# The own mask moved out of the gathered records into packed bits

### Which function is being tuned?

```python
def reference(x, adj, ...):            # x 4096x128 f32, adj 4096x4096 int32
    a = (adj == 1)                     # layer 0: mean over the neighbours
    agg = einsum('ij,jf->if', a, x) / a.sum(1)
    x = layernorm(x + agg @ W0.T + b0)
    Wh = x @ W1                        # layer 1: graph attention
    e = leaky_relu((Wh @ a1)[:, None] + (Wh @ a2)[None, :], 0.2)
    e = where(adj > 0, e, -9e15)
    x = layernorm(x + elu(softmax(e, axis=1) @ Wh))
```

### What was edited?

The record loses its first 512 words (own mask). In their place: ScalarE's pass over the own groups, which found the reached nodes, now covers all four tiles of a group and writes its bytes to two alternating buffers; VectorE packs four nodes to a byte from them (`pack`), SyncE stores 64 KB a group to a DRAM scratch `edge_bits`, and GpSimd gathers 512 bytes a node from there, one more indirect DMA a chunk, in rounds 0 to 8 (`edges_of`). VectorE shifts and masks those words just before the chunk's scores (`chunk_mask`).

```diff
-REC = OWN + F + N
+REC = F + N
+EDGE_BIT = 3
+WORDS = OWN // 4
+def edges_of(r):
+    return [2 * r, 2 * r + 1] if r < 3 else [r + 3] if r + 3 < LEAST else []
...
 # SyncE, load()
-                        sp.wait_ge(reach_ready, (i - IN_SLOTS + 1) * ACT_REACH)
-                        sp.wait_ge(reach_end_ready, i - IN_SLOTS + 1)
+                        sp.wait_ge(reach_ready, (i - IN_SLOTS + 1) * NB)
...
+                for i, q in enumerate(OWN_ORDER[:-1]):
+                    sp.wait_ge(packed_ready, i + 1)
+                    sp.dma_start(edge_bits[q * P:(q + 1) * P, :], packed[:, i]).then_inc(edges_stored, 16)
...
 # GpSimd
+            def gather_edges(k):
+                if k == 0:
+                    pool.wait_ge(edges_stored, 16 * (NQ - 1))
+                    pool.wait_ge(edge_index_ready, 1)
+                if k >= LEAST:
+                    pool.wait_ge(mask_ready, OT + k - LEAST + 1)
...
+                pool.indirect_dma_start(edge_rows[:, k % LEAST], None, edge_bits[:, :], where, bounds_check=N // NB - 1,
+                                        oob_is_err=False).then_inc(edges_landed[k % LEAST], 16)
...
                 for c in there(sums_of(r), count):
                     chain(c)
+                for c in edges_of(r):
+                    gather_edges(c)
                 if r < count and r + REC_SLOTS < LEAST:
                     gather(r + REC_SLOTS)
...
 # ScalarE, find_reached(i)
-                for b in range(ACT_REACH):
-                    nc.scalar.activation(junk[:, b], own_in[:, i % IN_SLOTS, b], ACT.Relu,
+                if i >= 2:
+                    act.wait_ge(packed_ready, i - 1)
+                for b in range(ACT_REACH if i == NQ - 2 else NB):
+                    nc.scalar.activation(edges[:, i % 2, b].bitcast(F8), own_in[:, i % IN_SLOTS, b], ACT.Relu, scale=EDGE, saturate=False,
                                          accum_out=reach[:, (q - 1) * NB + b:(q - 1) * NB + b + 1]).then_inc(reach_ready, 1)
...
+            def own_edges(i):
+                act.wait_ge(own_landed[i % IN_SLOTS], 16 * (i // IN_SLOTS + 1))
+                act.wait_ge(packed_ready, i - 1)
+                nc.scalar.activation(edges[:, i % 2].rearrange("p b i -> p (b i)").bitcast(F8),
...
 # VectorE
+            def pack(i):
+                words = edge_words[:, i % 2]
+                dve.wait_ge(reach_ready, (i + 1) * NB)
+                for b in range(NB):
+                    picked = ONE_EACH << (EDGE_BIT + b)
+                    if b == 0:
+                        nc.vector.tensor_scalar(packed[:, i], words[:, 0], picked, None, ALU.bitwise_and).then_inc(packed_part, 1)
+                    else:
+                        dve.wait_ge(packed_part, i * (NB - 1) + b)
+                        nc.vector.scalar_tensor_tensor(packed[:, i], words[:, b], picked, packed[:, i], ALU.bitwise_and,
+                                                       ALU.bitwise_or).then_inc(
+                            packed_part if b < NB - 1 else packed_ready, 1)
...
+            def chunk_mask(k):
...
+                dve.wait_ge(edges_landed[k % LEAST], 16 * (k // LEAST + 1))
+                nc.vector.tensor_scalar(mask_words[:, OT + k], edge_rows[:, k % LEAST], edge_bit[:, column:column + 1],
+                                        valid_words[:, column:column + 1], ALU.logical_shift_right,
+                                        ALU.bitwise_and).then_inc(mask_ready, 1)
...
                 for i in range(2):
-                    find_reached(i)
                     own_binary(i)
...
                 place_nodes(0, early_tiles, EARLY)
+                for i in range(2):
+                    pack(i)
                 for i in range(2, NQ - 1):
-                    find_reached(i)
+                    if i == NQ - 2:
+                        find_reached(i)
                     own_binary(i)
...
+                    if i < NQ - 2:
+                        pack(i)
...
 # after the final list (VectorE): the 2048-element mask of the own nodes goes
-                nc.vector.tensor_scalar(mask[:, 0:OT, :]..., own_in[...], 0.0, None, ALU.is_gt, saturate=False)
+                pack(NQ - 2)
+                edge_places()
+                own_mask(NQ - 1)
...
 # VectorE, binary(k)
-                nc.vector.tensor_scalar(mask[:, OT + k], rec_in(k)[:, 0:OWN], 0.0, valid[:, column:column + 1],
-                                        ALU.is_gt, ALU.mult, saturate=False).then_inc(mask_ready, 1)
...
 # VectorE, scores(c, last)
+                if c >= OT:
+                    chunk_mask(c - OT)
```

More of the change, by code:

```diff
@@ L55 @@
 ACT_REACH = 3
+EDGE = 32768.0
+EDGE_BIT = 3
+WORDS = OWN // 4
+ONE_EACH = 0x01010101
 XW_BANK, XW_BANKS = 2, 3
@@ L124, in sem @@
             return ctx.enter_context(nc.semaphore(name))
+        edge_bits = nc.dram_tensor("edge_bits", (N // NB, WORDS), I32, kind="Internal").ap()
         arena = sb("arena", [P, max((REC_SLOTS - EARLY) * REC, IN_SLOTS * NB * OWN + N)], I32)
@@ L151, in build @@
         a01t_tiles = a01t.rearrange("p s w -> p (s w)").bitcast(F8).rearrange("p (s q i b) -> p s q i b", s=2, q=NQ, b=NB)
-        mask = sb("mask", [P, NT, OWN], F8)
+        mask = sb("mask", [P, NT, OWN], I8)
+        mask_words = mask.rearrange("p t i -> p (t i)").bitcast(I32).rearrange("p (t w) -> p t w", w=WORDS)
+        edges = a01[:, 1].rearrange("p (s b i) -> p s b i", s=2, b=NB)
+        edge_words = a01[:, 1].bitcast(I32).rearrange("p (s b w) -> p s b w", s=2, b=NB)
+        edge_rows = sb("edge_rows", [P, LEAST, WORDS], I32)
+        edge_index = sb("edge_index", [P, NK], U32)
+        edge_bit = sb("edge_bit", [P, NK], I32)
+        valid_byte = sb("valid_byte", [P, NK], I32)
+        valid_half = sb("valid_half", [P, NK], I32)
+        valid_words = sb("valid_words", [P, NK], I32)
         whs = sb("whs", [P, NT, HW], F32)
+        packed = whs[:, OT + LEAST:OT + LEAST + NQ - 1, 0:WORDS].bitcast(I32)
         f2 = sb("f2", [P, NT], F32)
@@ L191, in build @@
         f1_diag = x_own_sb
-        junk = a01[:, 0, 0:NB * OWN].rearrange("p (b i) -> p b i", b=NB)
         mark = sb("mark", [P, 1], F32)
@@ L220, in build @@
         end_index = sb("end_index", [P, 2], U32)
-        valid = sb("valid", [P, NK], F32)
         beyond = sb("beyond", [P, NK], F32)
@@ L261, in build @@
         end_landed = sem("end_landed")
+        edges_landed = [sem(f"edges_landed{i}") for i in range(LEAST)]
+        packed_part, packed_ready, edges_stored, edge_index_ready, valid_step = (
+            sem("packed_part"), sem("packed_ready"), sem("edges_stored"), sem("edge_index_ready"), sem("valid_step"))
         filled, consts, ones_ready, norm_consts = sem("filled"), sem("consts"), sem("ones_ready"), sem("norm_consts")
@@ L434, in gather @@
                     pool.wait_ge(binned, pieces_before(k - REC_SLOTS + 1))
-                    pool.wait_ge(mask_ready, OT + k - REC_SLOTS + 1)
                     pool.wait_ge(xb_ready, k - REC_SLOTS + 1)
@@ L452, in gather @@
                         rest_landed[s], 16)
+                if k >= LEAST:
+                    gather_edges(k)
+            def gather_edges(k):
+                if k == 0:
+                    pool.wait_ge(edges_stored, 16 * (NQ - 1))
+                    pool.wait_ge(edge_index_ready, 1)
+                if k >= LEAST:
+                    pool.wait_ge(mask_ready, OT + k - LEAST + 1)
+                column = place(k)
+                where = bass.IndirectOffsetOnAxis(ap=edge_index[:, column:column + 1], axis=0)
+                pool.indirect_dma_start(edge_rows[:, k % LEAST], None, edge_bits[:, :], where, bounds_check=N // NB - 1,
+                                        oob_is_err=False).then_inc(edges_landed[k % LEAST], 16)
             def chain(c):
@@ L481, in first_gathers @@
                 pool.wait_ge(own01_ready, NQ)
-                pool.wait_ge(mask_ready, OT)
+                pool.wait_ge(reach_ready, (NQ - 1) * NB + 1)
                 for k in range(EARLY + 1, REC_SLOTS):
@@ L490, in round_of @@
                         pool.wait_ge(y_ready, OT + r - 1)
-                    nc.gpsimd.tensor_tensor(xb[:, r % 2], rec_in(r)[:, OWN:OWN + F].bitcast(F32), b_rows[:],
+                    nc.gpsimd.tensor_tensor(xb[:, r % 2], rec_in(r)[:, 0:F].bitcast(F32), b_rows[:],
                                             ALU.add).then_inc(xb_ready, 1)
@@ L535, in find_reached @@
                 act.wait_ge(own_landed[i % IN_SLOTS], 16 * (i // IN_SLOTS + 1))
-                if i > 0:
-                    act.wait_ge(reach_ready, i * ACT_REACH)
-                for b in range(ACT_REACH):
-                    nc.scalar.activation(junk[:, b], own_in[:, i % IN_SLOTS, b], ACT.Relu,
+                if i >= 2:
+                    act.wait_ge(packed_ready, i - 1)
+                for b in range(ACT_REACH if i == NQ - 2 else NB):
+                    nc.scalar.activation(edges[:, i % 2, b].bitcast(F8), own_in[:, i % IN_SLOTS, b], ACT.Relu, scale=EDGE, saturate=False,
```

(51 more changed lines are left out.)

### What did one profiled run look like?

The page is one execution under the profiler, slowest core; times in us unless marked ns, Lnnn a source line. Parts: engine busy times, 40 slices in busy tenths (PEclk is TensorE's granted clock), DMA queues, the critical chain, the costliest instruction groups (busy, mean ns, idle before and its releaser), DMA issues.

```text
span 151.3 us, 2750 instructions; the slowest of 8 cores (144.8 to 151.3 us)
## 1 busy us (share of the span) xinstructions
PE 112.6 (74%) x903; PEld 98.8 (65%) x903; DVE 117.5 (78%) x305; ACT 64.7 (43%) x187; POOL 66.0 (44%) x69
## 2 busy tenths in 40 slices
PE   0091189896595499979199499999999997899800
PEld 0191188884385367867188489999998996678700
DVE  0757777989798999787683399998987967467792
ACT  3000755597700112466313754728264362653511
POOL 0300000404740889889757048988708345011011
PEclk9997558999999758999856999999999999999985
DMA  4799989999899999999999999999999600000002
GB/s 66 276 310 325 287 178 336 339 338 355 259 326 326 319 357 334 333 312 342 319 363 330 344 331 321 340 340 341 323 336 324 264 11 0 0 4 0 0 0 69
DMA packets 6213, 38.14 MB, mean 252 GB/s; under 512 B 953, under 2 KB 1593, under 8 KB 2483
## 3 DMA queue, kind: packets, MB, share of 16 engines
q0 software_dynamic: 3600, 26.62, 52.5%
q1 hardware_dynamic: 2160, 10.82, 22.1%
q10 hardware_dynamic: 432, 0.46, 1.6%
HBM read 40.11 MB, written 0.26 MB: 267 GB/s over the span
## 4 chain that ended last, share of the span: by engine, by line
PE 43%; DMA 33%; ACT 6%; issue 5%; DVE 5%; SPq 3%; POOL 2%; POOLq 0%; ACTq 0%
PE ps L781 23%; DMA arena<-own_t 21%; DMA arena<-rec_rest,index 12%; PE ps L847 8%; PE ps L773 4%; ACT a L539 3%; PE ps L758 2%; PE ps L690 2%; SPq L378 2%; PE ps L871 1%; PE ps L712 1%; ACT weights L593 1%; PE ps L752 1%; DVE x_own_sb L1192 1%; POOL arena L440 1%
## 5 line engine op out<-in xcount | busy, mean ns | idle before, releaser
L781 PE MATMUL ps<-xparts,a01t 128*128 128x257 f16 x384 | 52.5, 289 | 2.5 <-ACT a01t L576 2.2
L781 PEld LDWEIGHTS ps<-xparts,a01t 128*128 128x128 fp8e5 x384 | 39.5, 104 | 10.1 <-issue 2.2
L459 POOL TENSOR_TENSOR rstd<-vare,minus_half 128x1 f32<-128x1 f32 x16 | 21.7, 1413 | 30.5 <-DVE vare L1106 30.5
L576 ACT ACTIVATE a01t<-ps 128x512 f32<-128x512 f32 x22 | 12.6, 598 | 27.3 <-PE ps L773 27.1
L539 ACT ACTIVATE a<-arena 128x512 int8<-128x512 int32 x21 | 13.0, 618 | 18.1 <-DMA arena<-own_t 18.1
L773 PE MATMUL ps<-ident,a 128*128 128x128 f32 x96 | 14.3, 282 | 7.5 <-DVE a L1128 4.4
L679 PE MATMUL ps<-w0t_sb,arena 128*128 128x128 f32 x64 | 11.2, 347 | 11.5 <-DMA arena<-xt 7.2
L679 PEld LDWEIGHTS ps<-w0t_sb,arena 128*128 128x128 f32 x64 | 10.4, 255 | 11.6 <-issue 11.1
L773 PEld LDWEIGHTS ps<-ident,a 128*128 128x128 f32 x96 | 11.2, 144 | 8.6 <-DVE a L1128 5.1
L690 PE MATMUL ps<-xparts,own 128*128 128x257 f16 x128 | 15.6, 277 | 1.2 <-DVE own L978 1.2
L690 PEld LDWEIGHTS ps<-xparts,own 128*128 128x128 fp8e5 x128 | 12.5, 99 | 3.6 <-DVE own L978 1.8
(11 more groups left out here) (136 smaller groups left out, 205.6 us busy)
## 6 DMA issues: line engine op xcount, KB each, us to landing
arena<-own_t SPq DMA_DIRECT2D x8, 1024.0 KB, 16.9
arena<-xt SPq DMA_DIRECT2D x4, 512.0 KB, 7.7
x_own_sb<-x_own ACTq DMA_DIRECT2D x1, 256.0 KB, 15.3
w_all_sb<-w_all SPq DMA_DIRECT2D x1, 129.0 KB, 9.1
out<-arena SPq DMA_DIRECT2D x1, 128.0 KB, 1.8
out<-arena ACTq DMA_DIRECT2D x1, 128.0 KB, 2.0
arena<-rec_first,index POOLq DMA_INDIRECT x6, 18.1
arena<-rec_rest,index POOLq DMA_INDIRECT x6, 19.9
```

Source lines behind the costliest of these rows:

```text
L459: nc.gpsimd.tensor_tensor(rstd[:, c % OT:c % OT + 1], vare[:, c % OT:c % OT + 1], minus_half[:, 0:1], ALU.pow).then_inc(rstd_ready, 1)
L576: nc.scalar.activation(a01t[:, k % 2, half * N // 8:(half + 1) * N // 8].bitcast(F32), ps[:, 2 + half, :], ACT.Copy).then_inc(copied, 1)
L781: mm = nc.tensor.matmul(ps[:, 4 + k % 2, 0:XW], a01t_tiles[:, k % 2, q, :, b], xparts[:, q * NB + b, :], start=(q == 0 and b == 0), stop=( ...
```

### How fast was the old version?

| what | value |
|---|---|
| median of 3 runs | 153.07 us (153.02 to 154.55) |
| the profiled execution | 153.07 us |
| its span on the slowest core, core 5 | 151.3 us (cores 144.8 to 151.3) |
| PE, DVE, ACT, POOL busy | 74%, 78%, 43%, 44% |
| bytes moved by DMA | 38.14 MB, mean 252 GB/s |
| DMA busy by slice (40 slices) | 4799989999899999999999999999999600000002 |
| granted TensorE clock by slice | 9997558999999758999856999999999999999985 |
| chain that ended last | PE 43%, DMA 33%, ACT 6%, issue 5%, DVE 5% |

### Did it help?

The kernel now needs 5.4% more time.

The changed kernel is slower: the ratio to the kernel before is 1.0535, 95% interval 1.0455 to 1.0616, against a median of 153.05 us. Its four executions took 159.76, 161.66, 170.68 and 172.91 us; in the last two some cores ran at a lower clock than the rest, and the ratio, like every median and ratio further down, leaves out such executions and those over 1.5% above the fastest of their kernel. The profiled one took 161.66 us.

A forecast was written before the change was run, and what follows sets the result against it. It took full DMA (some 326 GB/s) up to about 75 us, then TensorE from round 5, as limits; 1.4 us at round 3 plus perhaps half a microsecond of TensorE stall gave 153.07 - 1.9 = 151.2 us, range 148.8 to 154.4 us.

The forecast's parts named there:

- ScalarE's extra work: Own groups: a fourth pass of about 0.6 us a group and group 2's wait, 1.5 us on the final list, mostly hidden.
- gathers already queued: Around the final list: queued early gathers keep DMA full and so mostly hide the list's 1.5 us delay.
- That wait: Own groups: group 2, begun at 25.87 us before, must wait for the first packing behind the early list.
- the 0.48 us mask: VectorE, each round: losing this mask pays for the packing and the small operations ahead of round 0.
- the 1.4 us that the prediction expected at round 3: Up to round 3: about 0.45 MB left of the bytes saved, at 326 GB/s, saves 1.4 us.
- from round 5 on TensorE is full, so fewer bytes buy nothing: From round 5 on: TensorE busy 10.00 of 10.00 us, so the gain must come before.
- the 1.9 us forecast for the whole change: Whole kernel: 1.4 us at round 3 plus perhaps half a microsecond from a shorter TensorE stall there.
- the extra gathers of rounds 0 to 2: GpSimd: two more gathers in each round, 1.0 to 1.3 us each with gaps; `rstd` later, mostly before its use.
- The rival way: GpSimd can't take 2.6 us more a round; with the later list TensorE loses about 2.5 us: 155.5 us; slower by over 1%: 0.19.

The follow-up runs named there:

- old front: Changed kernel with the kernel before's three ScalarE tiles and one VectorE tile a group, no packing or stores: 153.21 us with edge gathers, 148.75 us without.
- runs with cheap packing: Changed kernel with three of VectorE's four packing operations a group left out: 157.34 us with two byte buffers, 155.04 us with four.

### Why was the prediction wrong?

The prediction said 151.2 us, 1.9 us faster; the changed kernel takes 160.7 us. Step by step from one measured kernel to the next, in the order short record, edge gathers, front, it is 152.6 - 3.9 + 4.5 + 7.5 = 160.7 us. The last two prices hardly depend on the order: 4.2 and 7.7 us in the other one.

**The main cause: the list of the reached nodes comes late.** The prediction gave ScalarE's extra work 1.5 us on the final list and called it mostly hidden, since gathers already queued would keep DMA full. In fact the final list comes 6.2 us later on the mean of the cores (40.1 to 46.4 us), the final index 7.0 us later (46.8 to 53.7) and round 0 begins 9.0 us later (48.3 to 57.3). Nothing hides it: DMA's share fell to 0.54 between 50 and 62 us on the slowest core. The changed kernel with the old front put back, its edge gathers kept, took 153.2 us, so the front costs 7.5 us. Two parts make it, and each stands behind the other. VectorE packs with four operations one behind the other, 1.1 to 1.3 us a group, some 7 us for the six groups ahead of the final list. In return it no longer takes six maxima of about 0.6 us, but two of them lay ahead of the early list, where it has to wait for ScalarE anyhow. And ScalarE writes its bytes to two buffers in turn, so group 2 waits for the packing of group 0, which VectorE does only behind the early list: 5.4 to 7.5 us of standing still on the eight cores. That wait was seen in advance; in this kernel it cost VectorE only 1.0 us, as VectorE was late itself. With the early list 0.4 us later, this is about 7.0 - 2.4 + 1.0 + 0.4 = 6.0 of the 6.2 us. Four buffers alone moved the list 1.3 us, one packing operation of four alone 2.2 us, both together the whole 6.5 us. The index loses 0.7 us more than the list, as on five of the eight cores the granted clock was 0.67 behind the list (see the last part). From index to round 0 there are now 3.6 us and not 1.55: the seventh packing and the six small operations on places.

**VectorE's balance was struck over the wrong stretch.** The prediction let the 0.48 us mask that leaves each round pay for packing. The packing lies ahead of round 0, where VectorE had little idle time (on core 5 of the kernel before it was busy 17.49 of the 20 us from 21 to 41 us), and the masks leave the rounds behind it. They don't leave for good either: from round 6 on a shift and mask of 0.39 us a chunk stands in for the one of about 0.5 us. Rounds 0 to 3 did get 1.2 us shorter (24.2 to 23.0), close to the 1.4 us that the prediction expected at round 3, so the credit exists, but the debt was 9.0 us by then. That packing had been given no price of its own is the plain form of this miss.

**The step "from round 5 on TensorE is full, so fewer bytes buy nothing" was read from one stretch of one core.** The stretch of 10.00 busy us in 10.00, from 95 to 105 us, came from core 5, which reached round 3 some 3 us later than the mean of the cores (75.7 against 72.5 us), with its records landed. In that stretch DMA's share is 1.00 as well, so a second limit stood there. In the same stretch cores 1, 2 and 7 have 7.70, 7.38 and 8.50 us. On core 1 of the kernel before, VectorE waits for records nine times behind round 3, up to 1.95 us, and TensorE is busy 35.38 of the 40 us from 75 to 115 us; with nothing in its way it has 38.0. Short records with the old front and no edge gathers took 148.75 us, 3.9 us below the kernel before. On the mean of the cores they gave 3.2 us, and 2.4 of these lie between round 3 and the last layer-0 sums (59.1 to 56.7 us). The short record and its cheaper mask, which no run told apart, were worth 3.9 us without the gathers, twice the 1.9 us forecast for the whole change, and were then spent.

**GpSimd was named as the risk and priced too low.** The prediction looked at the extra gathers of rounds 0 to 2 and expected `rstd` to be late there, mostly before its use. The twelve edge gathers together cost 4.2 to 4.5 us: without them the kernel took 156.5 us with the new front, and 148.75 against 153.2 us with the old one. And the hurt lies behind round 3, not in the first three rounds: with the old front they add 0.4 us up to round 3, 3.5 us from there to the last layer-0 sums and 0.8 us behind them (mean of the cores). There GpSimd needs 6.2 to 7.1 us for each of rounds 3 to 5 and 8.0 to 8.2 us for round 6, and waits for no other engine, against TensorE's 6.6 us. It wasn't `rstd` that came late, but `xb`, which VectorE needs for the layer-0 result of a chunk: 3.4 to 5.7 us of waits on a core of the changed kernel, 5.2 to 9.5 us with the old front. The rival way that the prediction named, to 155.5 us, had the two mechanisms, late list and full GpSimd, but gave both together 2.5 us.

The Trainium skill, "DMA: Bandwidth & Descriptors", section "SWDGE vs HWDGE vs iDMA", says that for transfers issued from GpSimd a GpSimd core computes the descriptors in software. The trace agrees in that every gather takes time of GpSimd itself, and one of few bytes isn't cheap: in the changed kernel an edge gather of 64 KB holds it for 1.05 us (median of 96) and one of 1 MB (half a record a node) for 1.00 us, with 1.5 us the longest.

### What carries over to other kernels?

Before a byte saving is counted, price the instructions that replace the bytes, on the engine and in the stretch where they run: here 3.9 us of shorter records were bought with 7.5 us ahead of the first round and 4.5 us of gathers. Operations in front of a list that everything else waits for count in full, and two buffers between two engines in different program order are a wait. When two limits lie close together, taking one away shows little; cross the two, and read every core before an engine is called full. A stretch that came out even can hold a gain and a loss: here 2.6 us of each in the later rounds.

### What did the runs show of the hardware?

- An indirect gather's price for GpSimd hardly follows its size. In the changed kernel, over the eight cores, it was 1.05 us in the median (1.00 to 2.07) for 128 rows of 512 bytes, and 1.00 us (0.93 to 1.52) for 128 rows of 8 KB. The first gather of a record, 128 rows of 8.5 KB, took 1.99 us in the median and up to 2.40 us; why wasn't tried. The edge gather's data landed 3.4 to 14.4 us after issue, with medians of 4.2 to 8.6 us on the eight cores.
- A 64 KB store issued by SyncE was at times seen as done very late: one issued at 48.30 us, beside the record gathers, let GpSimd go on at 67.1 us, after a wait of 7.05 us. On two more cores of the runs with cheap packing GpSimd waited 4.8 and 2.4 us for it, and not at all on the others. The cause of the spread wasn't looked for.
- The clock made the late list later still. In the changed kernel TensorE stood idle for 2.08 or 2.09 us ahead of the list's numbering on every core. Behind it, on cores 0, 4, 5, 6 and 7, its 32 products took 5.38 us at a granted clock of 0.66 to 0.67, some of it at the lower level of 1.2 GHz, and the final index came 7.95 us behind the list; on cores 1, 2 and 3 they took 3.74 us at 1.00, all at 2.4 GHz, and the index came after 6.36 us. In the kernel before the idle time was 1.0 to 1.2 us on seven cores and 2.10 us on core 5, and the clock stayed at 1.00 on all. Why it fell the one time and not the other is open. Core 0 of the changed kernel, and core 5 of the kernel before:

```profile
core 0: us, PE busy (x) PEld busy (x) DVE busy (x) ACT busy (x) POOL busy (x), PEclk, DMA share, GB/s
49.30:54.30 5.00, 5.00 (x34) 3.78 (x31) 4.75 (x14) 0.00 (x0) 0.00 (x0) 0.66 0.99 339
```

```profile
42.10:45.60 3.50, 3.50 (x35) 3.06 (x33) 3.43 (x12) 0.00 (x0) 1.05 (x1) 1.00 0.99 315
```
